# Layer 4 of a graph network: 148 of 1563 edge tiles computed as dense weight matrices on TensorE instead of gathered rows

### What is the reference?

```python
h = relu(layernorm(x))
# layer 4
all_h = einsum('ni,rio->rno', h, weight)          # 8 relations, 128 x 128 each
msg = all_h[edge_type, src] * edge_weight
out = segment_sum(msg, dst, num_segments=6250)
x = x + out + h @ loop_weight
```

### Which lines change?

The first 148 tiles of layer 4 are handled without gathers. For each tile VectorE makes a one-hot matrix of the source row within its block (128 x 128) and a matrix with the edge weight at column (source block, node, relation) (128 x 784: 49 blocks x 2 nodes x 8 relations). TensorE multiplies them; four, two or one tile make a pack that sums in PSUM (101 packs), and ScalarE copies a pack into `weights3`. Eight packs make a bundle (13 bundles): 49 matmuls with h, eight with the relations, one that puts 16 node sums into a 64-node window, and an add. Keys for this are computed at the start of layer 3. The dense steps are spread over the turns by a cost credit; the self product's steps start when they are done, one every third turn.

```diff
+PACKS3 = ((4, 36), (2, 76), (1, 148))
+WIN3, SLOTS3, NQ3 = 2, 16, 3
...
-        sum_banks = ps[4:8]
+        sum_banks = {1: ps[4:8], 3: ps[5:8]}
...
-            g0 = 0 if layer in (1, 3) else npg
+            g0 = (npg, 0, npg, ng3)[layer]
...
+            if layer == 3:
+                pack_cost = 1.1 * (nt3 * 1700.0 + len(bundles3) * (nb * 400.0 + 2000.0))
...
-            per_turn, credit = pack_cost / (ng - g0), 0.0
+            per_turn, credit = pack_cost / (ng - g0) / (0.8 if layer == 3 else 1.0), 0.0
+            if layer == 2:
+                plan.append(("keys3", dict(rows=s_key3.up(), spread=s_key3T.up(), total=s_key3T.up())))
+            dense3_left = layer == 3
...
-                if turn % 4 == 3:
+                if turn % 3 == 2 and not dense3_left:
                     next(self_steps, None)
...
+                elif kind == "pair3":
+                    i, slot = st["i"], st["i"] % NQ3
+                    if st["count"]:
+                        dve.wait_ge(s_count3.handle, st["count"])
...
+                    dve.tensor_scalar(srow3[:, slot, :], iota_b[:, :], src_row3[:, i:i + 1], None, ALU.is_equal)
+                    dve.tensor_scalar(pairs3[:, slot, :], iota3, key3[:, i:i + 1], wt[:, i:i + 1], ALU.is_equal, ALU.mult
+                                      ).then_inc(s_pair3.handle, 1)
...
+                elif kind == "count3":
+                    slot = st["i"] % NQ3
+                    pe.wait_ge(s_pair3.handle, st["pair"])
+                    if st["free"]:
+                        pe.wait_ge(s_cev3.handle, st["free"])
+                    for b, (q0, q1) in enumerate(((0, st["half"]), (st["half"], nb))):
+                        last = pe.matmul(ps[st["bank"] + b][:, 0:(q1 - q0) * w3], srow3[:, slot, :],
+                                         pairs3[:, slot, q0 * w3:q1 * w3], start=st["start"], stop=st["stop"])
+                    last.then_inc(s_count3.handle, 1)
+                elif kind == "mult3":
+                    q0, q1, width = st["q0"], st["q1"], st["width"]
...
+                    for q in range(q0, q1):
+                        last = pe.matmul(ps[4][:, 0:width], h[:, q, :], weights3[:, q, 0:width], start=q == 0, stop=q == nb - 1)
...
+                elif kind == "rels3":
...
+                    for r in range(n_rel):
+                        last = pe.matmul(ps[4][0:st["slots"], P:2 * P], by_rel[:, :, r], wrel[:, r * P:(r + 1) * P],
+                                         start=r == 0, stop=r == n_rel - 1)
...
+                elif kind == "evict3":
...
+                    for b, (q0, q1) in enumerate(((0, st["half"]), (st["half"], nb))):
+                        last = act.copy(weights3[:, q0:q1, st["place"]:st["place"] + w3],
+                                        ps[st["bank"] + b][:, 0:(q1 - q0) * w3].rearrange("p (q c) -> p q c", c=w3))
...
+        def vector_keys3(dve, st):
...
+            for u, members in enumerate(bundles3):
+                a, b = members[0], members[-1] + 1
+                nodes = first_col[:, u * SLOTS3:u * SLOTS3 + (b - a) * WIN3].rearrange("p (k w) -> p k w", w=WIN3)
+                for w in range(WIN3):
+                    dve.tensor_scalar(nodes[:, :, w], pack_abs[:, a:b], base[:, u:u + 1], float(w), ALU.subtract, ALU.add)
...
+            dve.wait_ge(s_key3T.handle, st["spread"])
...
+            dve.tensor_scalar(key3[:, :], f_rel, 1.0, None, ALU.subtract).then_inc(s_key3.handle, 1)
```

More of the change, by code:

```diff
@@ L90, in gnn_program @@
                   for v in range(len(g_forms)) if v == 0 or g_forms[v - 1] != g_forms[v]]
+    nt3 = PACKS3[-1][1]
+    ng3 = nt3 // TPG
+    packs3 = [(t, n) for k, (n, end) in enumerate(PACKS3) for t in range(PACKS3[k - 1][1] if k else 0, end, n)]
+    pack3_of = {t0 + j: k for k, (t0, n) in enumerate(packs3) for j in range(n)}
+    per3 = SLOTS3 // WIN3
+    bundles3 = [list(range(k, min(len(packs3), k + per3))) for k in range(0, len(packs3), per3)]
+    w3 = WIN3 * n_rel
     chunks = [(c, min(CH, nb - c)) for c in range(0, nb, CH)]
@@ L162, in gnn_program @@
         wrel = third[:, 2 * rblk:2 * rblk + n_rel * P]
+        at3 = 2 * rblk + n_rel * P
+        iota3 = third[:, at3:at3 + nb * w3]
+        pairs3 = third[:, at3 + nb * w3:at3 + (1 + NQ3) * nb * w3].rearrange("p (s k) -> p s k", s=NQ3)
+        at3 += (1 + NQ3) * nb * w3
+        srow3 = third[:, at3:at3 + NQ3 * P].rearrange("p (s r) -> p s r", s=NQ3)
+        assert at3 + NQ3 * P <= nb * H3 // 2
+        weights3 = acc[:, 1, :].rearrange("p (q c) -> p q c", c=SLOTS3 * n_rel)
         tmp_words = sb("tmp", [P, 4 * CH * P])
@@ L267, in gnn_program @@
         s_place = sem("s_place")
+        s_key3 = sem("s_key3")
+        s_key3T = sem("s_key3T")
+        s_idx3 = sem("s_idx3")
+        s_iota3 = sem("s_iota3")
+        s_pair3 = sem("s_pair3")
+        s_count3 = sem("s_count3")
+        s_cev3 = sem("s_cev3")
+        s_mult3 = sem("s_mult3")
+        s_sum3 = sem("s_sum3")
+        s_rels3 = sem("s_rels3")
+        s_out3 = sem("s_out3")
+        s_place3 = sem("s_place3")
+        s_put3 = sem("s_put3")
         s_glo = sem("s_glo")
@@ L568, in plan_edges @@
             slots = (H3_SLOT, HP_SLOT, H3_SLOT, NSLOT)[layer]
-            banks = len(sum_banks)
+            banks = len(sum_banks.get(layer, far_banks))
             if layer:
                 slot_free.clear()
-            g0 = 0 if layer in (1, 3) else npg
+            g0 = (npg, 0, npg, ng3)[layer]
             sums = 2 if layer < 2 else 1
@@ L713, in plan_reload, with plan_dense3, finish @@
                         yield cost
+            def plan_dense3():
+                n_pair3, n_cnt3, n_cev3, running = {}, {}, {}, iter(())
+                n_mult, n_sum, n_rels, n_out, n_put, n_add = ({} for _ in range(6))
+                half = (nb + 1) // 2
+                def finish(u):
+                    width = len(bundles3[u]) * w3
+                    st = dict(u=u, width=width, slots=width // n_rel, cev=s_cev3.value, mult=s_mult3.up(), sum=s_sum3.up(),
+                              rels=s_rels3.up(), out=s_out3.up(), place=s_place3.up(), put=s_put3.up(), sum_free=n_sum.get(u - 1, 0),
+                              rels_free=n_rels.get(u - 1, 0), out_free=n_out.get(u - 1, 0), put_free=n_put.get(u - 1, 0),
+                              put2=n_put.get(u - 2, 0), add_free=n_add.get(u - 1, 0))
+                    n_mult[u], n_sum[u], n_rels[u], n_out[u], n_put[u] = (st[k] for k in ("mult", "sum", "rels", "out", "put"))
+                    for q0 in range(0, nb, MULTIPLY_STEP):
+                        plan.append(("mult3", dict(st, q0=q0, q1=min(nb, q0 + MULTIPLY_STEP))))
+                        yield MULTIPLY_STEP * 400.0
+                    for part in ("sum3", "rels3", "out3", "put3"):
+                        plan.append((part, st))
+                        yield 2000.0 if part == "rels3" else 0.0
+                    plan.append(("add3", dict(u=u, put=n_put[u], add=s_add.value)))
+                    n_add[u] = s_add.up()
+                    yield 0.0
+                for i in range(nt3 + NQ3 - 1):
+                    cost = 0.0
+                    if i < nt3:
+                        n_pair3[i] = s_pair3.up()
+                        plan.append(("pair3", dict(i=i, count=n_cnt3.get(i - NQ3, 0), pair=n_pair3[i])))
+                    t = i - NQ3 + 1
+                    if t >= 0:
+                        k = pack3_of[t]
+                        u, (t0, n) = k // per3, packs3[k]
+                        n_cnt3[t] = s_count3.up()
+                        plan.append(("count3", dict(i=t, pair=n_pair3[t], bank=2 * (k % 2), half=half, start=t == t0,
+                                                    stop=t == t0 + n - 1, free=n_cev3.get(k - 2, 0) if t == t0 else 0)))
+                        cost = 1700.0 + next(running, 0.0)
+                        if t == t0 + n - 1:
+                            n_cev3[k] = s_cev3.up()
+                            plan.append(("evict3", dict(place=(k % per3) * w3, bank=2 * (k % 2), half=half, done=n_cnt3[t],
+                                                        mult=n_mult.get(u - 1, 0) if k % per3 == 0 else 0)))
+                            if k == bundles3[u][-1]:
+                                for more in running:
+                                    cost += more
+                                yield cost
+                                running = finish(u)
+                                cost = 0.0
+                                for _ in range(0, nb, MULTIPLY_STEP):
+                                    yield next(running)
+                    yield cost
+                for cost in running:
+                    yield cost
@@ L761, in plan_edges @@
             turns = ng - g0 + max(behind for behind, _ in steps)
-            pack_steps = plan_packs() if layer == 0 else plan_reload() if layer == 2 else iter(())
```

(175 more changed lines are left out.)

20 lines of the change are left out of this document (18 added, 2 removed).

### What did one profiled run look like?

The page is one execution under the profiler, slowest core; times in us unless marked ns, Lnnn a source line. Parts: engine busy times, 40 slices in busy tenths (PEclk is TensorE's granted clock), DMA queues, the critical chain, the costliest instruction groups (busy, mean ns, idle before and its releaser), DMA issues.

```text
span 6061.2 us, 71859 instructions
## 1 busy us (share of the span) xinstructions
PE 4185.0 (69%) x19349; PEld 3379.2 (56%) x19358; DVE 3042.1 (50%) x9854; ACT 1251.2 (21%) x5118; POOL 3784.1 (62%) x3968
## 2 busy tenths in 40 slices
PE   3788888878888888888887799774444433333333
PEld 2344555567777777777777577533433333333333
DVE  6766666577777777777777322352222222222222
ACT  3333333333333333333333200150000000000000
POOL 0333334347777777777774577507777777777776
PEclk6689999975555555555555899985555555555555
DMA  3223333344444445444442566542222222222222
GB/s 103 70 95 114 115 126 119 130 130 137 137 137 137 137 137 137 137 137 137 137 137 84 184 226 226 174 172 53 53 53 53 53 53 53 53 53 53 53 53 67
DMA packets 303775, 668.78 MB, mean 110 GB/s; under 512 B 79488, under 2 KB 171676, under 8 KB 291084
## 3 DMA queue, kind: packets, MB, share of 16 engines
q0 software_dynamic: 162960, 385.61, 24.0%
q1 hardware_dynamic: 138396, 277.63, 12.7%
q10 hardware_dynamic: 2016, 0.92, 0.1%
HBM read 536.01 MB, written 127.83 MB: 110 GB/s over the span
## 4 chain that ended last, share of the span: by engine, by line
PE 34%; POOL 25%; issue 19%; DVE 14%; DVEq 4%; ACT 2%; DMA 1%; SPq 0%; ACTq 0%; POOLq 0%
POOL third L1072 15%; PE ps L1822 13%; PE ps L1777 13%; POOL rows L1072 10%; DVE oneh L1368 5%; PE ps L1807 4%; DVEq L1416 3%; PE ps L1790 2%; DVE turned_words L1425 1%; DVE acc L1419 1%; DVE tmp L1424 1%; ACT h L1187 1%; PE ps L1737 1%; DVE stats L1255 0%; ACT h L1117 0%
## 5 line engine op out<-in xcount | busy, mean ns | idle before, releaser
L1777 PE MATMUL ps<-oneh,rows 128*128 128x64 f32 x4380 | 1067.1, 425 | 1171.3 <-issue 1027.5
L1072 POOL DMA_INDIRECT rows<-tab_rel,third x1563 | 1477.6, 945 | 508.0 <-issue 476.0
L1777 PEld LDWEIGHTS ps<-oneh,rows 128*128 128x128 f32 x4380 | 975.5, 328 | 1273.2 <-issue 1116.2
L1072 POOL DMA_INDIRECT rows<-tab_h,idx_src x790 | 768.5, 973 | 906.2 <-PE ps L1790 541.2
L1072 POOL DMA_INDIRECT third<-tab_hp,idx_src x936 | 898.9, 960 | 285.3 <-issue 285.3
L1845 PE MATMUL ps<-third 64*128 64x128 f32 x3126 | 809.5, 437 | 269.1 <-DVE third L1454 260.5
L1419 DVE TENSOR_TENSOR acc<-acc,ps 128x128 f32 (+1 forms) x782 | 193.2, 247 | 1510.8 <-PE ps L1777 1450.8
L1845 PEld LDWEIGHTS ps<-third 64*128 64x128 f32 x3126 | 694.6, 324 | 342.9 <-DVE third L1454 334.1
L1822 PE MATMUL ps<-third,h 128*120 128x385 bf16 (+18 forms) x4704 | 860.3, 330 | 33.1 <-DMA h<-cnt_d 21.1
L1209 ACT ACTIVATE turned_words<-turned_words 128x128 f32<-128x128 f32 x1563 | 463.4, 297 | 1355.2 <-DVE turned_words L1467 1355.2
L1072 POOL DMA_INDIRECT rows<-tab_hp,idx_src x627 | 601.1, 959 | 208.2 <-issue 190.8
(11 more groups left out here) (186 smaller groups left out, 3635.9 us busy)
## 6 DMA issues: line engine op xcount, KB each, us to landing
cnt_d<-h SPq DMA_DIRECT2D x48, 1568.0 KB, 5.8
h<-cnt_d SPq DMA_DIRECT2D x48, 1568.0 KB
third<-dst_flat SPq DMA_DIRECT2D x390, 128.0 KB, 3.3
tab_rel<-rows SPq DMA_DIRECT2D x49, 512.0 KB, 3.0
rows<-tab_rel,third POOLq DMA_INDIRECT x1563
third<-tab_hp,idx_src POOLq DMA_INDIRECT x936
rows<-tab_h,idx_src POOLq DMA_INDIRECT x790
third<-tab_pb SPq DMA_DIRECT2D x391, 32.0 KB
```

What stands on the lines that cost most here:

```text
L1072: pool.indirect_dma_start(out=to[:, t, 0:n], out_offset=None, in_=table[:, :], in_offset=bass.IndirectOffsetOnAxis(ap=idx[:, col:col + 1], ...
L1777: last = pe.matmul(bank[:, 0:WIN], row[:, t, 0:P], oneh[:, sl, t, :], start=t == 0, stop=t == m - 1)
```

### How long did it take before?

| what | value |
|---|---|
| time, median of 3 | 6063.58 us (6060.12 to 6067.15) |
| profiled execution | 6062.96 us, span 6061.2 us |
| PE busy | 4185.0 us (69%) |
| DVE busy | 3042.1 us (50%) |
| ACT busy | 1251.2 us (21%) |
| POOL busy | 3784.1 us (62%) |
| granted TensorE clock, mean | 0.637 |

### Faster or slower?

New time over old: 0.9729, so faster.

The changed kernel took 5898.68 us (median of 4 runs, 5895.41 to 5901.14) against 6061.85 us for the kernel before in the same comparison: a ratio of 0.9729, 95% interval 0.9712 to 0.9746. The profiled execution took 5901.14 us, its span is 5899.3 us.

A forecast was written before the change was run, and what follows sets the result against it. The prediction took GpSimd's gathers, 1.25 us each, to set layer 4's pace. From 6063.6 us it took 185 us for 148 gathers and added 17 us for keys and leftover self products: 5896 us, range 5870 to 5950.

The forecast's parts named there:

- 148 gathers at 1.25 us come off the path: Layer 4, GpSimd: the change takes 148 of 1563 gathers away, 148 x 1.25 = 185 us off the path.
- A gather costs 1.25 us whatever the other engines do: Layer 4: gathers wait only for their own issue, so each costs 1.25 us, a turn of four tiles 5.0 us.
- TensorE's new work fits beside the scatters, and wide streams may raise the clock: Layer 4, TensorE: about 3.0 us dense work plus 1.95 us a turn, 4.95 us at half clock, under the gathers' 5.0.
- The computation of the keys costs 12 us, the leftover self products 5 us: Key chain ahead of layer 3, partly hidden behind the first count load: about 12 us; self products at the end: about 5.
- The strongest way to be slower: Layer 4: half-clock TensorE stands 1.4 us per dense tile behind VectorE and ScalarE, 207 us, about 6100 us; slower: chance 0.05.

### Why was the prediction right, and where it missed?

The main cause is the number of gathers. In layer 4 GpSimd issues one indirect gather of 128 rows every 1.25 us, waits for nobody once it has begun (0.6 us for TensorE in the whole layer), and the kernel ends 23 to 29 us after the last one has started. 148 of 1563 fewer are 185 us less at that pace. Two runs frame it: with the dense work done but all 1563 gathers kept, the kernel took 6074.29 us (one execution) beside 6057.54 to 6065.68 us for the kernel before, so none of the gain came from anywhere else; with the 148 gathers gone and no dense work in their place (so without those sums), it took 5878.7 us, and its trace is 16.2 us shorter than the changed kernel's, 9.8 us of it in the gathers and 5.4 us in the tail, so the dense work costs about 15 us of the 185.

*148 gathers at 1.25 us come off the path.* Right: the stretch from first to last gather fell by 173.2 us, and 148 x 1.2501 = 185 us less a slowing of 12 us is just that.

*A gather costs 1.25 us whatever the other engines do.* This step failed, and it is the term that the sum left out. The pace went to 1.2585 us, 12 us over the layer. VectorE's new 128 x 784 compare, 695 ns for each of 148 tiles, holds a gather that comes to one of two points while it runs: of the 77 gathers that took over 0.97 us from 4130 to 5350 us, 68 overlap one, and nearly all of these end about 0.12 or 0.82 us behind the compare's end. With the compare written with two inputs (1031 ns) the pace fell further back, 1799.8 us from first to last instead of 1779.5, and the kernel took 5914.22 us; without dense work the pace was 1.2515 us. In layer 4 the kernel before showed nothing of it: its longest gather there took 1007 ns, and the longest VectorE instructions, twelve 128 x 512 adds of 0.69 us with one input in PSUM, held none. But its trace had the sign in the other layers, whose gathers go through the same line and took up to 1444 ns:

```profile
L1072 POOL DMA_INDIRECT third<-tab_hp,idx_src x936: 942/949/1187, 1314.7 to 3265.9; - x188
L1072 POOL DMA_INDIRECT rows<-tab_h,idx_src x790: 941/947/1444, 120.8 to 3889.9; - x198
```

The longest of them, with the compare beside it:

```profile
1172.44 0.68 DVE L1373 TENSOR_TENSOR oneh<-iota_b,far_rel 128x512 bf16<-128x512 f32 x1
...
1172.50 1.44 POOL L1072 DMA_INDIRECT rows<-tab_h,idx_src  x1 [4.02 <-PE ps L1790]
```

That gather began 0.06 us behind a compare with two SBUF inputs and ended 0.82 us behind the compare's end, just as the held gathers of the changed kernel do. So the term could have been read before the run.

*TensorE's new work fits beside the scatters, and wide streams may raise the clock.* Right. The prediction allowed for 3.0 us of dense work a turn of four tiles at half clock (1.2 GHz), 4.95 of 5.0 us with the scatters. From 4300 to 5300 us the granted clock rose from 0.50 to a mean of 0.75, which mixes the levels of 1.2 and 2.4 GHz, and TensorE was busy 691 us of 1000. The count of a tile took 2.3 us against bounds of 1.3 and 2.6, a product with h 0.38 us against 0.51 at half clock. Put into half the turns, the same work went at a granted clock of 0.90 to 0.96, GpSimd waited 2.4 us for TensorE, and the time (5890.89 us) did not rise. The table of the page "TensorE: Matmul & The Clock Gate" in the Trainium skill, section "What's actually happening", has the same two levels, 1.2 GHz idle and 2.4 GHz busy. Here the stretch behind the dense work, with scatters and some self products at 46% busy, was at half again, and all of the layer's extra clock came with the dense work.

*The computation of the keys costs 12 us, the leftover self products 5 us.* Both were estimates for which the prediction named no row. The first was too much: the chain of small VectorE instructions delayed TensorE's first product of layer 3 by 5.0 us beyond what was there already, and layer 4's first gather came 5.5 us later (1.1 to 5.5 us in the five traces of kernels with the keys, as the layers ahead vary by a few us). The second was near: 5.8 us more from the last gather to the end. So 185 - 12 - 5.5 - 5.8 = 162 us, against a predicted 185 - 17 = 168. That the predicted 5896 us lies so close to the measured 5898.68 is in part luck: of the missing 12 us, the 6.5 us too many for the keys gave back half, and the kernel before, taken at 6063.6 us, had a median of 6061.85 us in the comparison.

*The strongest way to be slower*, TensorE at half clock standing 1.4 us per dense tile behind VectorE and ScalarE, a figure for which no row was named, did not occur. No wait of that kind reached the gathers: GpSimd stood 0.6 us behind TensorE. From 4300 to 5300 us TensorE's scatters stood 62.1 us behind VectorE's one-hots, as much as before the change (102.3 us in 1600 us), and 246.7 us with no releaser that the profile shows, most likely for want of rows.

### What carries over to other kernels?

When one engine issues gathers at a fixed pace and waits for nobody, its count times that pace is the length of the stage, and work taken from it to an idle engine is a gain as long as that engine's busy time per turn stays under the pace; bound it at the lower clock level, and what the clock gives on top is reserve. Then look for what the new work takes back from the gathers themselves: compare the longest and the mean duration of a gather in both traces, not only the idle time before it. The wide VectorE compares on SBUF beside GpSimd's gathers were not free, and the form with two SBUF inputs did not avoid it; adds of the same length with one input in PSUM held no gather. Look for such gathers in every layer of the trace of before, not only in the one that changes.

### What did the runs show of the hardware that was not expected?

- Gathers that were held beside a wide VectorE compare ended at two distances from it: 0.81 to 0.84 us behind the compare's end, as if held near their start, or 0.11 to 0.12 us behind it, as if held near their end. Against the pace of the kernel before (1.2501 us), compares of 695 ns with one SBUF input cost layer 4 about 0.08 us each (12 us over 148 compares), compares of 1031 ns with two SBUF inputs 0.22 us each (32 us). Adds of 0.69 us with one input in PSUM cost nothing (no gather beside them over 0.95 us).
- The granted clock was higher in the stretches with more dense work: 0.50 with scatters and some self products (TensorE 46% busy), 0.75 with the dense work spread over the layer (69%), 0.90 to 0.96 with twice as much of it per turn (79 to 85%). So twice the dense work per turn did not take twice the busy time.
